# A gated cross-attention block: batch 0's front in float32, batch 2's front ahead of the first attention product

## The diff under test

Batch 0's front is computed in plain float32, from copies instead of split parts. Batch 2's front (all but its last energy tile) is placed ahead of `attend(0, 0)` and uses the banks that batch 1's front used. Batch 0's ctx is loaded in four tile loads on two queues. The last batch's norms are taken in groups of two, one and one row tiles instead of two and two. All engines' lists of steps have a new order.

```diff
         def turn_bank(b, j):
-            return pv_ps[j] if b == 1 else front_ps[j]
+            return pv_ps[j] if b in (1, 2) else front_ps[j]
 
         def qk_bank(b, i):
-            return (ffn_ps[0], ffn_ps[2])[i] if b == 1 else (front_ps[2], front_ps[0])[i]
+            return (ffn_ps[0], ffn_ps[2])[i] if b in (1, 2) else (front_ps[2], front_ps[0])[i]
+        def norm_group(b, h):
+            first, after = ((0, 2), (2, 3), (3, 4))[h] if b == LAST else (2 * h, 2 * h + 2)
+            return slice(first, after), 2 * b + h + 1
...
+            def load_ctx0(t):
+                sp.dma_start(ctx_rows[:, 0, t, :], ctx[0, t * P:(t + 1) * P, :]).then_inc(ctx0_in[t], 16)
...
-            load_ctx(0)
+            load_ctx0(0)
+            load_ctx0(2)
             load_x(0, 0)
+            load_ctx(1)
             load_x(0, 1)
-            load_ctx(1)
             load_x(0, 2)
+            load_x(0, 3)
+            load_ctx(2)
             load_weights()
-            load_x(0, 3)
...
+            def copy_ct(b, j):
+                act.wait_ge(turned, 1)
+                act.activation(ct_full[:, 0, :], turn_bank(b, j)[:, :], ACT.Copy).then_inc(ct_full_done, 1)
+            def copy_q(b, i):
+                act.wait_ge(qk_done, 1)
+                act.wait_ge(bias_in, 32)
+                act.activation(qk_full[:, 0, :], qk_bank(b, i)[:, :], ACT.Identity, bias=b_q[:, 0:1]).then_inc(q_full_done, 1)
+            def copy_wqk():
+                act.wait_ge(w_turned, 1)
+                act.activation(wqk_full[:, :], w_turn_bank[:, :], ACT.Copy).then_inc(wqk_full_done, 1)
...
+            for t in (1, 3):
+                act.dma_start(ctx_rows[:, 0, t, :], ctx[0, t * P:(t + 1) * P, :]).then_inc(ctx0_in[t], 16)
...
+            def copy_ct2(b, j):
+                dve.wait_ge(turned, 2)
+                dve.tensor_copy(ct_full[:, 1, :], turn_bank(b, j)[:, :]).then_inc(ct2_full_done, 1)
+            def copy_k(b, i):
+                dve.wait_ge(qk_done, 2)
+                dve.wait_ge(bias_in, 32)
+                dve.tensor_scalar(qk_full[:, 1, :], qk_bank(b, i)[:, :], b_k[:, 0:1], None, ALU.add).then_inc(k_full_done, 1)
...
             def project(b, i):
...
                 for j in range(CT):
                     c = slice((i * CT + j) * P, (i * CT + j + 1) * P)
+                    if b == 0:
+                        last = pe.matmul(qk_bank(b, i)[:, :], wqk_full[:, c], ct_full[:, j, :], start=j == 0, stop=j == CT - 1)
+                        continue
                     last = split_product(qk_bank(b, i)[:, :], wqk_hi[:, c], wqk_lo[:, c], ct_hi[:, j, :], ct_lo[:, j, :],
                                          j == 0, j == CT - 1)
...
             def energy(b, m):
...
                 if b == 1:
                     pe.wait_ge(exp_done, m + 1)
+                if b == 2 and m < 3:
+                    pe.wait_ge(exp_done, T + m + 1)
...
+                if b == 0:
+                    pe.matmul(energy_bank(b, m)[:, :], qk_full[:, 0, c], qk_full[:, 1, :], start=True, stop=True)\
+                      .then_inc(energy_done, 1)
+                    return
```

More of the change, by code:

```diff
@@ L112, in gated_block @@
         ctx_in = [sem(f"ctx_in{b}") for b in range(B)]
+        ctx0_in = [sem(f"ctx0_in{t}") for t in range(T)]
         x_in = [[sem(f"x_in{b}{l}") for l in range(T)] for b in range(B)]
@@ L222, in _ @@
             store(0, 1)
+            turn_x(2, 1)
             turn_z(1, 1)
+            turn_x(2, 2)
             turn_z(1, 2)
             store(0, 2)
+            turn_p(3, 0)
+            store(0, 3)
             turn_x(2, 3)
             turn_z(1, 3)
-            store(0, 3)
-            turn_p(3, 0)
+            turn_p(3, 1)
+            turn_x(3, 0)
+            turn_z(2, 0)
+            turn_p(3, 2)
+            turn_p(3, 3)
             store(1, 0)
-            turn_p(3, 1)
-            turn_z(2, 0)
+            turn_x(3, 1)
+            store(1, 1)
+            turn_x(3, 2)
             turn_z(2, 1)
[L234 to L238, removed]
+            turn_x(3, 3)
             store(1, 2)
-            turn_x(3, 2)
             turn_z(2, 2)
-            turn_x(3, 3)
             store(1, 3)
@@ L332, in _ @@
             rstd_x(0, 0)
+            norm_x(0, 0)
             rstd_x(0, 1)
-            norm_x(0, 0)
+            rstd_x(0, 2)
             norm_x(0, 1)
-            rstd_x(0, 2)
+            norm_x(0, 2)
             scale_weights(0)
+            rstd_x(0, 3)
             scale_weights(1)
-            norm_x(0, 2)
-            rstd_x(0, 3)
             norm_x(0, 3)
             scale_weights(2)
+            mean_x(1, 0)
             scale_weights(3)
-            mean_x(1, 0)
+            rstd_x(1, 0)
             mean_x(1, 1)
-            rstd_x(1, 0)
+            norm_x(1, 0)
             mean_x(1, 2)
-            norm_x(1, 0)
             rstd_x(1, 1)
+            rstd_x(1, 2)
+            norm_x(1, 1)
             mean_x(1, 3)
-            norm_x(1, 1)
+            norm_x(1, 2)
+            mean_x(2, 0)
             rstd_y(0, 0)
@@ L354, in _ @@
             rstd_y(0, 1)
+            mean_x(2, 1)
             norm_z(0, 1)
-            rstd_x(1, 2)
-            mean_x(2, 0)
-            norm_x(1, 2)
             rstd_x(1, 3)
-            mean_x(2, 1)
+            rstd_y(0, 2)
+            rstd_x(2, 0)
+            norm_z(0, 2)
+            mean_x(2, 2)
             norm_x(1, 3)
[L362 to L365, removed]
+            rstd_y(0, 3)
             norm_x(2, 0)
-            norm_o(0, 0)
[L368 to L374, removed]
+            mean_x(2, 3)
+            rstd_x(2, 1)
+            norm_z(0, 3)
+            mean_x(3, 0)
+            rstd_x(2, 2)
+            rstd_y(1, 0)
+            norm_o(0, 0)
             norm_z(1, 0)
+            rstd_y(1, 1)
+            norm_x(2, 1)
             rstd_x(2, 3)
-            norm_x(2, 1)
-            rstd_y(1, 1)
+            norm_z(1, 1)
             norm_x(2, 2)
+            rstd_x(3, 0)
+            mean_x(3, 1)
             rstd_y(1, 2)
-            mean_x(3, 1)
             norm_x(2, 3)
-            norm_z(1, 1)
+            norm_o(0, 1)
             norm_z(1, 2)
-            rstd_x(3, 0)
-            norm_o(0, 1)
+            mean_x(3, 2)
             rstd_y(1, 3)
             norm_z(1, 3)
+            rstd_y(2, 0)
+            norm_z(2, 0)
+            rstd_x(3, 1)
             norm_x(3, 0)
-            rstd_y(2, 0)
-            rstd_x(3, 1)
-            norm_z(2, 0)
             norm_x(3, 1)
             norm_o(1, 0)
-            mean_x(3, 2)
             rstd_y(2, 1)
             norm_z(2, 1)
+            mean_x(3, 3)
+            rstd_x(3, 2)
+            rstd_y(2, 2)
+            rstd_x(3, 3)
+            norm_x(3, 2)
             norm_o(1, 1)
[L399 to L402, removed]
+            norm_x(3, 3)
             norm_z(2, 2)
-            norm_x(3, 2)
-            norm_x(3, 3)
-            norm_o(2, 0)
             rstd_y(2, 3)
             norm_z(2, 3)
+            norm_o(2, 0)
             rstd_y(3, 0)
@@ L424, in turn_hi @@
                 act.wait_ge(turned, CT * b + j + 1)
-                if b > 0 and j == 0:
+                if b > 1 and j == 0:
                     act.wait_ge(qk_done, 2 * b)
@@ L513, in _ @@
             act.preload_act_table(ACT.Exp)
-            turn_hi(0, 0)
+            copy_ct(0, 0)
+            copy_wqk()
+            turn_hi(1, 0)
+            x_hi(0, 0)
+            turn_hi(1, 1)
             weights_qk_hi()
-            turn_hi(0, 1)
-            x_hi(0, 0)
+            copy_q(0, 0)
+            gate_tanh()
             x_hi(0, 1)
[L519 to L522, removed]
+            project_hi(1, 0)
+            x_hi(0, 2)
@@ L536, in _ @@
             p_hi(0, 3)
-            sum_x(1, 0)
-            x_hi(0, 2)
-            sum_x(1, 1)
-            gate_tanh()
-            square_x(1, 0)
-            square_x(1, 1)
[L543 to L548, removed]
+            project_hi(2, 0)
+            exp(1, 0)
+            project_hi(2, 1)
+            exp(1, 1)
+            square_x(1, 0)
+            sum_x(1, 1)
+            x_hi(0, 3)
@@ L549, in _ @@
+            row_factor(1, 0)
+            exp(1, 2)
+            p_hi(1, 0)
+            row_factor(1, 1)
+            sum_x(1, 2)
+            x_hi(1, 0)
+            p_hi(1, 1)
+            row_factor(1, 2)
+            exp(1, 3)
+            p_hi(1, 2)
+            row_factor(1, 3)
+            square_x(1, 1)
+            square_x(1, 2)
+            p_hi(1, 3)
             sum_x(1, 3)
[L550 to L553, removed]
+            exp(2, 0)
@@ L569, in _ @@
[L569 to L581, removed]
             exp(2, 1)
             exp(2, 2)
+            z_hi(0, 1)
+            row_factor(2, 0)
+            weights_hi(3)
+            square_x(2, 0)
+            sum_x(2, 2)
@@ L584, in _ @@
+            exp(2, 3)
+            row_factor(2, 1)
+            square_x(2, 1)
+            z_hi(0, 2)
             p_hi(2, 0)
-            square_x(2, 1)
```

(262 more changed lines are left out.)

251 lines of the change are left out of this document (106 added, 145 removed).

## What the kernel has to compute

```
# per batch: the "front" (query, key, energy), softmax, attention, feed-forward
query = ctx @ Wq.T + bq                        # 512 x 128
key = ctx @ Wk.T + bk
attention = softmax(query @ key.T)             # 512 x 512
x = x + tanh(g_xattn) * (layernorm(x) @ attention.T)
out = (layernorm(x) @ weight) * scale          # 512 x 512
v = max(norm(out), 1e-7)                       # norm of each row
out = out * tanh(v) / (v + 1e-7)
out = out * min(0.99 / max(norm(out), 1e-7), 1)
x = x + tanh(g_ffn) * out
```

## The kernel as it stood

| what | value |
|---|---|
| time, median of 3 runs | 140.59 us (140.58 to 140.81) |
| profiled execution: its own time, its span | 140.98 us, 138.9 us |
| TensorE (PE) busy | 122.3 us, 88% of the span |
| VectorE (DVE) busy | 105.1 us, 76% |
| ScalarE (ACT) busy | 84.2 us, 61% |
| GpSimd (POOL) busy | 78.5 us, 57% |
| VectorE: the last update of one row tile (`final`), mean | 740 ns, 16 times |
| VectorE: mean of its other large steps (`x_lo`, `z_lo`, `stats_y`, `p_lo`) | 682 to 771 ns |
| first attention product (`attend(0, 0)`) starts | 29.82 us |

### Profiler output for the unedited kernel

How to read it: one execution, slowest core, us unless ns; L and a number is a source line. 1 busy time by engine, 2 the same in 40 slices (tenths; PEclk the granted TensorE clock), 3 DMA queues, 4 the chain that set the end, 5 groups by cost and what they waited for, 6 DMA issues and landing times. The chain is left out here.

```text
span 138.9 us, 2040 instructions
## 1 busy us (share of the span) xinstructions
PE 122.3 (88%) x547; PEld 62.5 (45%) x547; DVE 105.1 (76%) x239; ACT 84.2 (61%) x208; POOL 78.5 (57%) x148
## 2 busy tenths in 40 slices
PE   6789799959999998899997999999979999997900
PEld 2448584624556463465543544444334444442300
DVE  0174998699999997699968799698965696774442
ACT  0536399778999989588538489649208206242220
POOL 2045929762789245969999177962693544642020
PEclk9999999999999999999999999999999999999995
DMA  4979875999609999989499854689997942819404
GB/s 93 315 263 376 159 230 109 177 250 220 138 29 187 187 183 302 167 164 235 85 170 258 255 110 121 129 217 185 213 194 187 225 94 56 221 50 256 172 0 151
DMA packets 58954, 24.77 MB, mean 178 GB/s; under 512 B 51904, under 2 KB 54208, under 8 KB 58944
## 3 DMA queue, kind: packets, MB, share of 16 engines
q1 hardware_dynamic: 58080, 24.39, 75.9%
q10 hardware_dynamic: 864, 0.26, 1.1%
HBM read 7.87 MB, written 4.19 MB: 87 GB/s over the span
## 5 line engine op out<-in xcount | busy, mean ns | idle before, releaser
L993 PE MATMUL ffn_ps<-w_hi,zt 128*128 128x512 f16 x64 | 24.3, 379 | 2.0 <-DVE y_rows L753 0.9
L993 PE MATMUL pv_ps<-pt,xt 128*128 128x512 f16 x64 | 24.3, 380 | 1.7 <-DMA xt<-x_parts 1.6
L994 PE MATMUL pv_ps<-pt,xt 128*128 128x512 f16 x64 | 24.3, 379 | 0.0
L995 PE MATMUL pv_ps<-pt,xt 128*128 128x512 f16 x64 | 24.3, 379 | 0.0
L995 PE MATMUL ffn_ps<-w_lo,zt 128*128 128x512 f16 x64 | 24.2, 379 | 0.0
L994 PE MATMUL ffn_ps<-w_hi,zt 128*128 128x512 f16 x64 | 24.2, 379 | 0.0
L479 ACT ACTIVATE z_parts<-zn 128x512 f16<-128x512 f32 x16 | 10.0, 626 | 12.4 <-POOL zn L317 12.4
L293 POOL TENSOR_SCALAR xn<-x_rows,x_nm,x_rstd 128x512 f32<-128x512 f32 x16 | 15.0, 937 | 3.3 <-DVE x_parts L700 2.9
L473 ACT ACTIVATE x_parts<-xn 128x512 f16<-128x512 f32 x16 | 10.0, 623 | 11.0 <-POOL xn L293 10.9
L317 POOL TENSOR_SCALAR zn<-y_rows,y_nm,y_rstd 128x512 f32<-128x512 f32 x16 | 15.5, 969 | 1.9 <-issue 1.5
L486 ACT ACTIVATE squares<-ffn_ps,f_unit 128x512 bf16<-128x512 f32 x16 | 10.8, 677 | 6.8 <-PE ffn_ps L995 6.7
(11 more groups left out here) (108 smaller groups left out, 249.4 us busy)
## 6 DMA issues: line engine op xcount, KB each, us to landing
x_rows<-in_x SPq DMA_DIRECT2D x16, 256.0 KB, 3.4
out<-y_rows SPq DMA_DIRECT2D x16, 256.0 KB, 2.4
ctx_rows<-in_ctx SPq DMA_DIRECT2D x4, 512.0 KB, 5.4
ws_rows<-in_L_ffn_weight SPq DMA_DIRECT2D x1, 1024.0 KB, 10.0
scale_all<-in_L_ffn_scale SPq DMA_DIRECT2D x1, 256.0 KB, 10.1
xt<-x_parts SPq DMA_TRANSPOSE x16, 3.3
pt<-p_parts SPq DMA_TRANSPOSE x16, 3.3
zt<-z_parts SPq DMA_TRANSPOSE x16, 3.2
```

Source lines behind the costliest of these rows:

```text
L993: pe.matmul(dst, lhs_hi, rhs_hi, start=start, stop=False)
L994: pe.matmul(dst, lhs_lo, rhs_hi, start=False, stop=False)
L995: return pe.matmul(dst, lhs_hi, rhs_lo, start=False, stop=stop)
```

## Expected

The prediction took TensorE to bound the kernel once attention has begun. Its terms, 5.9 - 1.5 + 0.3 = 4.7 us off 140.59, gave about 135.9 us, range 133.4 to 138.8.

## Timing with the edit

The edit saved 2.7% of the run time.

The kernel after took 137.28 us (median of 4 runs, 135.64 to 137.51) against 140.69 us before (4 runs, 140.58 to 140.81). The ratio is 0.973 (95% interval 0.969 to 0.978): 3.4 us faster. The profiled execution took 137.51 us with a span of 135.5 us, against a span of 138.9 us before.

The account below looks back on a forecast made before the run.

Parts of the forecast that it names:

- TensorE bounds the kernel once attention has begun: From 29.82 to 45.00 us TensorE is busy 15.13 of 15.18 us; its later named waits come to 4.2 us.
- counts nearly in full, at 5.9 us: Batch 2's transposes (0.88 us), projection products (2.9) and three energy tiles (about 2.1) leave TensorE's stream behind the first attention product.
- the start would hold within 0.5 us of 29.8 us: The first attention product stays within 0.5 us of 29.8 us, though batch 2's front is put ahead of it.
- the first energies of batch 0 some 2 us earlier: Batch 0's float32 front needs no split before its products and ctx comes in tiles: first energies some 2 us earlier.
- the last attention operand: Batch 0, ahead of the start: VectorE takes on about 4.8 us, drops or delays other work; operand ready at about old time.
- the strongest way to the other side: VectorE finishes batch 0's softmax after batch 2's front; start slips over 5 us, about 142 us in all; slower 0.10.
- Given back: In the stretch after the start, VectorE was full: 1.5 us allowed for new waits for attention sums and feed-forward operands.
- The end: At the kernel's end, the last row tiles' separate norms spare part of one 0.74 us update: 0.3 us counted.

## Looking back

### Why the prediction was right, and the terms that were not

The forecast was 135.9 us, 133.4 to 138.8, faster; measured were 137.28 us.

- **What it rested on held.** It said that TensorE bounds the kernel once attention has begun, so that batch 2's front (turns, projections, three energy tiles), taken out of that stretch, counts nearly in full, at 5.9 us. This is the main cause of the gain: TensorE's work from the first attention product to the last feed-forward product fell from 97.68 to 91.19 us and the stretch from 102.1 to 95.5 us. With that move alone undone, TensorE's work there was 97.61 us again and the ratio to the kernel before was 0.998 and, in a second run, 1.010, against 0.973 with it: the whole gain. Of the 97.61 us, 1.3 us came from products at half clock just behind the start, so that the move itself is worth some 5 us of work. (The order of the kernel with the move undone was made by hand. In its stretch TensorE stood idle for only 2.2 us, so no waits there explain its time, but another order might start it earlier: the runs show what the move is worth in this opening.)
- **The step that failed: the start would hold within 0.5 us of 29.8 us.** It came at 34.01 us, and these 4.2 us took back most of the 6.6 us that the stretch had gained. The forecast expected the first energies of batch 0 some 2 us earlier than before, and the last attention operand, by the work that VectorE takes on, at about the old time. The energies came 1.0 us later (16.61 against 15.64 us): 3.0 us of the miss. From there to the end of the last attention operand it took 2.7 us more than before (12.6 against 9.9 us), where the forecast leaves room for about 2: 0.7 us of the miss. The last 0.5 us lie between that operand and the start.
- **Why the energies were late.** The forecast had counted VectorE's steps, but not the loads that this engine's list waits for: the copy of batch 0's key, which the energies need, stands behind the statistics of all four row tiles of x. In six profiles the first energy followed the statistic of row tile 3 by 4.2 to 4.5 us, wherever that fell between 12.2 and 14.9 us. With the key copied ahead of two of these statistics, and filler products that keep TensorE's clock up, the energies came at 15.29 us.
- **Why earlier energies did not help much.** With the key copied early the last attention operand still came only 0.3 us earlier than in the kernel after, with VectorE busy 17.33 of the 17.40 us before 34 us. That VectorE's amount of work alone set the operand is argued, not shown. The forecast did say that VectorE takes on more ahead of the start, and named a late start by it as the strongest way to the other side; it put that at over 5 us and judged it unlikely. It was 4.2 us.
- **How much of the late start the moved front made.** With batch 2's front put back, the start was not earlier: 34.4 and 34.5 us, with 5.1 and 5.4 us of TensorE idle before it. In these two runs the statistic of x's row tile 3 came 1.6 to 1.7 us later than in the kernel after; from it to the start it was 20.5 and 20.7 us, against 21.8 with the front ahead. So, by this subtraction, the front costs the start some 1.2 us and the rest of the new opening about 3 us. Most of the front's part lies behind the last attention operand (4.8 us from its end to the start, 3.9 with the front put back). From the first energy to that operand it was 12.6 us either way: with two subtractions of 0.6 us each gone from its list, VectorE waited 0.89 us for ScalarE instead. How the 3 us divide between the later loads, the order of VectorE's list and the float32 products was not isolated.
- **Given back: 1.5 us allowed, next to nothing measured.** TensorE's named waits in the stretch went from 4.2 to 4.3 us. The stretch even lost 0.6 us more of TensorE's work than the 5.9 us counted; no run traces that.
- **The end: 0.3 us counted, 1.0 measured.** From the last product to the end the span takes 6.0 us instead of 7.0; with the last norms in pairs again it took 6.9. A whole update of 0.75 us and a factor leave the end of the chain, not a part of one. With pairs the whole span was no longer, 135.6 against 135.5 us, so the gain is shown for the tail alone.

The sum of the measured terms is 4.2 - 6.6 - 1.0 = -3.4 us, which is the difference of the two spans. Against the forecast's 0 - 4.4 - 0.3, the start is off by 4.2 us one way, and the stretch and the end by 2.2 and 0.7 us the other way. That the total is off by only 1.3 us is in part luck.

TensorE's clock was a suspect that proved innocent of the late start: the granted clock fell to 0.51 in the projection of batch 0, but with nine filler products the clock stayed at 1.00, the projection took 3.60 instead of 5.29 us, and the first energy came at 16.70 us, no earlier.

### What to carry to other kernels

Work of the engine that is full pays when it is moved to a time in which that engine waits anyway; ask then what the other engines must do earlier for it. Before a start is called safe, go through the list of the engine that feeds it for waits on loads, not only for its steps: a step that needs no load is as late as the latest load ahead of it. And test a suspected delay at more than one place: a projection shorter by 1.7 us did not move the first energy, and a key copied earlier moved it by 1.3 to 1.4 us, but the start by only 0.3 to 0.6 us.

### What the runs showed of the hardware

- A float32 product of 128 x 128 by 512 columns is two records in the trace, 0.43 us from start to start at full clock (eight in 3.60 us, of which the last one's own length is 0.59 us), so 0.86 us for the product, against 0.69 us for the three products of split parts at 0.23 us. Plain float32 saves the splits, not TensorE time. The Trainium skill, "FP8 and Floating Point Precision", section "TensorE Precision Notes", says that true FP32 takes 4 passes through the array; four times the 0.22 us of a 16-bit product here is 0.88 us, which agrees.
- VectorE's subtraction of the attention parts took 0.74 us as a rule and 1.33 us at 27.88 us in the kernel after, while GpSimd multiplied weights (`ws_rows`, 1.28 us from 27.37 us on). Over the whole kernel this step's mean rose from 771 to 828 ns. The Trainium skill, "SBUF — State Buffer", section "SBUF: two separate sides", says that a VectorE operation with two SBUF inputs and a GpSimd operation that reads SBUF exclude each other on a shared pair of ports, so that one waits for all of the other; the two rows agree with that, and no run here took the multiplication away.
- In six profiles of kernels with the new opening the statistic of row tile 3 starts anywhere from 12.2 to 14.9 us, as its load lands, and the first energy follows it; before, that statistic stood in VectorE's list behind the first maxima, at 19.55 us. In the first four runs of each the kernel after scattered more (135.64 to 137.51 us) than the one before (140.58 to 140.81). But the kernel before spread from 140.55 to 142.14 us in later runs, so that a wider scatter of the kernel after, and its cause, are not shown.
